# Slot 28 of the cross-attention: the transposes of the second half's tokens placed between the out-projection's groups, in one PSUM bank

**Profiler page.** How to read it: one execution, slowest core, us unless ns; L and a number is a source line. 1 busy time by engine, 2 the same in 40 slices (tenths; PEclk the granted TensorE clock), 3 DMA queues, 4 the chain that set the end, 5 groups by cost and what they waited for, 6 DMA issues and landing times.

```text
span 1344.8 us, 18685 instructions
## 1 busy us (share of the span) xinstructions
PE 1248.6 (93%) x6496; PEld 932.5 (69%) x6496; DVE 968.0 (72%) x1770; ACT 736.6 (55%) x1454; POOL 674.4 (50%) x535
## 2 busy tenths in 40 slices
PE   6997899999998989999999899999998999999996
PEld 5875677767776664444465447888887888888874
DVE  3785798999899997788665756655555675666676
ACT  5479898989998881121133234544453444444441
POOL 4128988888898860221751135534343453333331
PEclk9999899999999999999999999999998999999999
DMA  5004100122220024001300012222211122111110
GB/s 176 16 26 143 67 27 25 36 91 87 87 71 1 1 84 107 16 8 62 150 24 16 16 47 87 87 71 70 72 66 61 58 86 78 63 64 63 48 48 32
DMA packets 37213, 81.98 MB, mean 61 GB/s; under 512 B 3808, under 2 KB 8160, under 8 KB 35200
## 3 DMA queue, kind: packets, MB, share of 16 engines
q1 hardware_dynamic: 37120, 80.79, 17.9%
HBM read 74.41 MB, written 6.36 MB: 60 GB/s over the span
## 4 chain that ended last, share of the span: by engine, by line
PE 71%; DVE 16%; ACT 5%; issue 5%; POOL 2%; DMA 1%; SPq 1%; DVEq 0%; POOLq 0%; ACTq 0%
PE psum L540 10%; PE psum L542 10%; PE psum L541 10%; PE psum L615 7%; PE psum L629 6%; PE psum L972 4%; DVE arena L1743 4%; PE psum L653 3%; PE psum L640 3%; ACT arena L1025 3%; PE psum L724 2%; PE psum L740 2%; PE psum L991 2%; PE psum L861 1%; PE psum L635 1%
## 5 line engine op out<-in xcount | busy, mean ns | idle before, releaser
L1464 POOL TENSOR_TENSOR arena<-arena 128x1024 f32<-128x1024 f32 x128 | 300.6, 2373 | 44.0 <-DVE arena L1743 43.9
L1400 POOL TENSOR_TENSOR w_split<-arena,w_split 128x512 fp32r<-128x512 f32 x128 | 168.1, 1333 | 280.2 <-ACT w_split L1025 280.2
L1743 DVE TENSOR_TENSOR_SCAN arena<-psum,arena 128x512 f32<-128x512 f32 x256 | 292.2, 1202 | 16.6 <-ACT psum L1025 16.6
L615 PEld LDWEIGHTS psum<-prm,arena 128*128 128x128 f32 x1024 | 118.7, 142 | 111.9 <-issue 63.3
L1025 ACT ACTIVATE psum<-arena,amat 128x508 f32<-128x508 f32 x256 | 173.3, 709 | 30.4 <-DVE arena L1743 29.4
L615 PE MATMUL psum<-prm,arena 128*128 128x128 f32 x1024 | 148.9, 280 | 39.9 <-DVE arena L1743 36.3
L1025 ACT ACTIVATE arena<-psum,ssmC 128x256 f32<-128x256 f32 x448 | 177.4, 484 | 10.7 <-PE psum L615 10.7
L1025 ACT ACTIVATE arena<-arena 128x512 f32<-128x512 f32 (+2 forms) x86 | 64.1, 749 | 210.0 <-DVE arena L2035 209.1
L1025 ACT ACTIVATE arena<-psum,prm 128x512 f32<-128x512 f32 (+1 forms) x130 | 91.2, 708 | 150.3 <-PE psum L542 71.7
L629 PE MATMUL psum<-prm,arena 128*128 128x128 f32 x1024 | 133.9, 273 | 0.1
L629 PEld LDWEIGHTS psum<-prm,arena 128*128 128x128 f32 x1024 | 116.8, 141 | 0.4 <-ACT arena L1025 0.3
(11 more groups left out here) (234 smaller groups left out, 2566.4 us busy)
## 6 DMA issues: line engine op xcount, KB each, us to landing
arena<-wq SPq DMA_DIRECT2D x64, 256.0 KB, 2.6
arena<-wo SPq DMA_DIRECT2D x64, 256.0 KB, 3.0
arena<-bc_scratch SPq DMA_DIRECT2D x8, 1024.0 KB, 5.0
arena<-win SPq DMA_DIRECT2D x16, 256.0 KB, 3.7
v_keep<-row SPq DMA_DIRECT2D x16, 256.0 KB, 2.1
arena<-v_keep SPq DMA_DIRECT2D x1, 4096.0 KB, 12.9
arena<-xT SPq DMA_DIRECT2D x8, 256.0 KB, 6.7
x_tok<-wv SPq DMA_DIRECT2D x1, 2048.0 KB, 7.7
```

The lines of the kernel that those rows point to most:

```text
L615: last = nc.tensor.transpose(hT[:, c, b % 2, e, :], hst[:, (2 * k + e) % 4, b * L:(b + 1) * L], ident)
L1400: gp.tensor_tensor(out_, whole, hi.bitcast(F32), ALU.subtract).then_inc(done, 1)
L1464: gp.tensor_tensor(bu[:, i % 4, :, :], dtu[:, (2 * j + e) % 4, :].unsqueeze(1).to_broadcast([P, NG, HT]), Brep[:, q * NG:(q + 1) * NG, :], ...
L1743: v.tensor_tensor_scan(hst[:, i % 4, :], decay_bank(i), bu[:, (k // NG * 2 + e) % 4, k % NG, :], 0.0, ALU.mult, ALU.add).then_inc(S.scan_d ...
```

**Starting point.**

| | before |
|---|---|
| time, median of 3 | 1346.36 us (1346.12 to 1351.07) |
| profiled execution, its own time | 1346.63 us |
| its span | 1344.8 us |
| TensorE busy | 1248.6 us (93%) |
| VectorE, ScalarE, GpSimd busy | 72%, 55%, 50% |
| mean granted TensorE clock | 0.986 |

**Task.**

```python
def _layernorm(x, axis=-1, eps=1e-05):
    m = jnp.mean(x, axis=axis, keepdims=True)
    v = jnp.var(x, axis=axis, keepdims=True)
    return (x - m) / jnp.sqrt(v + eps)
...
    def _L1_xattn_ref(query, kv, Wq, bq, Wkv, bkv, Wo, bo):
        HID = 512
        NHEAD = 32
        NKV = 8
        HDIM = 128
        G = NHEAD // NKV
        B, L, _ = query.shape
        Lk = kv.shape[1]
        scale = jnp.asarray(1.0 / np.sqrt(HDIM), query.dtype)
        q = (query @ Wq + bq).reshape(B, L, NKV, G, HDIM)
        k_, v_ = jnp.split(kv @ Wkv + bkv, 2, axis=-1)
        k = k_.reshape(B, Lk, NKV, HDIM)
        v = v_.reshape(B, Lk, NKV, HDIM)
        scores = jnp.einsum('blkgd,bmkd->bkglm', q, k) * scale
        attn = jax.nn.softmax(scores, axis=-1)
        o = jnp.einsum('bkglm,bmkd->blkgd', attn, v).reshape(B, L, NHEAD * HDIM)
        return o @ Wo + bo
...
    # x and ctx_4096: (8, 128, 512) float32; the five other sub-layers are not touched
    x = _layernorm(x + _L0_attn_ref(x, ...))
    x = _layernorm(x + _L0_xattn_ref(x, ctx_4096, ctx_4096))
    x = _layernorm(x + _L0_ffn_ref(x, ...))
    x = _layernorm(x + _L1_attn_ref(x, ...))
    x = _layernorm(x + _L1_xattn_ref(x, ctx_4096, Wq, bq, Wkv, bkv, Wo, bo))
    x = _layernorm(x + _L1_ffn_ref(x, route_w, A, Bw))
```

**Modification.** In slot 28 turn 0 stays behind the scores; turns 1 to 3 now stand behind the first, second and third group of the out-projection, and the query projection comes last in the slot. All turns use bank 0, so a turn waits for the rest of the one before it. ScalarE, VectorE and GpSimd take up the same order: the copies of the probabilities and of the attention output, and their rests, come between those of the turns, and the split of the weights for a later query projection goes to the end of the slot.

```diff
--- before.py
+++ after.py
@@ -36,6 +36,7 @@
 OUT_AT = 86
 VAL_AT, VAL_STEP = 5, 5
 ROUTED_FROM = 40
+TURNING = 28
 
 
 UNITS = [(_m, _h) for _h in range(2) for _m in range(MD)]
@@ -898,7 +899,9 @@
             def turn_half(h, b, bk):
                 gb = h * HB + b
                 pe.wait_ge(S.x_done, lnc(3, gb))
-                if b >= 2:
+                if h and b:
+                    pe.wait_ge(S.x4_lo, gb)
+                elif b >= 2:
                     pe.wait_ge(S.x4_lo, gb - 1)
                 for k in range(KD):
                     last = nc.tensor.transpose(bank[bk][:, k * P:(k + 1) * P], x_tok[:, gb, k * P:(k + 1) * P], ident)
@@ -972,13 +975,10 @@
                         last = mm(bank[1][:, j * P:(j + 1) * P], qT[:, v % 2, j, b * L:(b + 1) * L],
                                   KT[:, v % NKV, gb * L:(gb + 1) * L], start=True, stop=True)
                     last.then_inc(S.s_ps, 1)
-                    if s == (NKV - 1) * HB:
-
-                        for i in range(HB):
-                            if i == 0:
-                                pe.wait_ge(S.p_rest, s - 1)
-                            turn_half(1, i, (2, 0)[i % 2])
-                    query(v + 1, b)
+                    if s == TURNING:
+                        turn_half(1, 0, 0)
+                    else:
+                        query(v + 1, b)
                 if 1 <= s <= NU * HB:
                     pe.wait_ge(S.p_norm, s)
                     if s >= 2:
@@ -1010,7 +1010,12 @@
                         last = mm3(bank[4 + rb][:, :], [osp[:, e, r % 3, j * P:(j + 1) * P] for e in range(2)],
                                    [wos[:, e, (rv * GQ + j) % 8, :] for e in range(2)],
                                    start=(rv % NKV == 0 and j == 0), stop=(rv % NKV == NKV - 1 and j == GQ - 1))
-                    last.then_inc(S.op_ps, 1)
+                        if j == GQ - 1:
+                            last.then_inc(S.op_ps, 1)
+                        elif s == TURNING:
+                            turn_half(1, j + 1, 0)
+                    if s == TURNING:
+                        query(v + 1, b)
                 for rb, step, bk in routed_at(s):
                     if rb < HB:
                         pe.wait_ge(S.p_rest, s)
@@ -1349,18 +1354,20 @@
                 if s < NU * HB:
                     act.wait_ge(S.p_es, s + 1)
                     av(pe_[:, s % 2, :], pe_[:, s % 2, :], ACT.Exp, scale=SQ).then_inc(S.p_exp, 1)
-                    if s == (NKV - 1) * HB:
-                        for i in range(HB):
-                            turned_half(1, i, (2, 0)[i % 2])
-                    query_out(v + 1, b)
-                    split_q((v + 1) * GQ + b + 3)
-                    split_o(s)
+                    if s == TURNING:
+                        turned_half(1, 0, 0)
+                    else:
+                        query_out(v + 1, b)
+                        split_q((v + 1) * GQ + b + 3)
+                        split_o(s)
                 if 1 <= s <= NU * HB:
                     r = s - 1
                     act.wait_ge(S.t_ps, r + 1)
                     if r >= 2:
                         act.wait_ge(S.av_ps, r - 1)
                     av(p_hi[:, r % 2, :], bank[2][:, :], ACT.Identity).then_inc(S.t_sb, 1)
+                if s == TURNING:
+                    turned_half(1, 1, 0)
                 if 2 <= s < NU * HB + 2:
                     r = s - 2
                     rv, rb = r // HB, r % HB
@@ -1370,10 +1377,17 @@
 
                     av(osp[:, 0, r % 3, :], bank[3][:, :], ACT.Identity,
                        bias=pc("bv")[:, rv % NKV:rv % NKV + 1]).then_inc(S.o_hi, 1)
+                if s == TURNING:
+                    turned_half(1, 2, 0)
+                    split_o(s)
+                    turned_half(1, 3, 0)
                 if s < 2:
                     act.wait_ge(S.val_in, 32)
                     act.wait_ge(S.d_out, B)
                 value_high(s)
+                if s == TURNING:
+                    query_out(v + 1, b)
+                    split_q((v + 1) * GQ + b + 3)
                 for rb, step, bk in routed_at(s):
                     if step in (0, 2):
                         routed(rb, step, bk)
@@ -1562,11 +1576,14 @@
 
             for s in range(SLOTS):
                 if s < 2 * NKV * HB:
-                    rest_q(s + 7)
+                    if s != TURNING:
+                        rest_q(s + 7)
                     rest_of(wos[:, 1, s % 8, :], wo_sb[:, s % 3, :], wos[:, 0, s % 8, :], S.wo_hi, s + 1, S.wo_lo)
                     rv, rb = s // HB, s % HB
                     rest_of(vsl[:, 1, s % 2, :], V[:, (rv // NKV) * HB + rb, (rv % NKV) * P:(rv % NKV + 1) * P],
                             vsl[:, 0, s % 2, :], S.vs_hi, s + 1, S.vs_lo)
+                    if s == TURNING:
+                        rest_q(s + 7)
                 for b in range(B):
                     if s == (0 if b < HB else (NKV - 1) * HB) + b % HB:
                         bias(b, 2 * B + b, "bo")
@@ -2078,13 +2095,17 @@
             for s in range(SLOTS):
                 if s < NU * HB:
                     soft_a(s)
-                    if s == (NKV - 1) * HB:
-                        for b in range(HB):
-                            x_rest(1, b, (2, 0)[b % 2])
+                    if s == TURNING:
+                        x_rest(1, 0, 0)
+                        turned_rest_p(s - 1)
+                        x_rest(1, 1, 0)
+                        o_rest(s - 2)
+                        x_rest(1, 2, 0)
+                        x_rest(1, 3, 0)
                     soft_b(s)
-                if 1 <= s <= NU * HB:
+                if 1 <= s <= NU * HB and s != TURNING:
                     turned_rest_p(s - 1)
-                if 2 <= s <= NU * HB + 1:
+                if 2 <= s <= NU * HB + 1 and s != TURNING:
                     o_rest(s - 2)
                 if 4 <= s < NU * HB + 4:
                     r = s - 4
```

**After the run.** Run time stayed within half a per cent, down by 0.16%.

| | before | after |
|---|---|---|
| time, median of 22 | 1346.69 us (1342.85 to 1351.07) | 1344.2 us (1342.1 to 1349.46) |
| after to before | | 0.9984, 95% interval 0.9977 to 0.999 |
| profiled execution, its own time | 1346.63 us | 1342.66 us |
| its span | 1344.8 us | 1340.9 us |
| mean granted clock | 0.986 | 0.988 |

The changed kernel is faster by 0.16% (0.10% to 0.23%). The predicted time was 1344.2 us, between 1341.6 and 1347.6 us.

A forecast was written before the change was run, and what follows sets the result against it. TensorE was taken to bound the kernel; in slot 28, 4.5 us, three 2.1 us periods and the projection give 13.6 us, plus a 0.3 us wait: 2.3 us less than 16.2. Predicted 1344.2 us, between 1341.6 and 1347.6 us.

The forecast's parts named there:

- TensorE bounds the kernel: Whole kernel: TensorE works without a gap in ordinary attention slots, so its idle and slow time in slot 28 can be won.
- turn 1 starts about 4.5 us after the scores: Slot 28: turn 1 cannot start before turn 0's rest, about 4.5 us after the scores, as before the change.
- three periods of 2.1 us and the query projection: Slot 28: after turn 1's start, three one-bank periods of 2.1 us and a 2.8 us projection, giving 13.6 us in all.
- the next query waits some 0.3 us: After slot 28: the next query waits some 0.3 us for the delayed eviction.
- the sum: Slot 28 and the next query's wait: 16.2 - 13.9 = 2.3 us less, all on TensorE's path.
- the change fills the waits with the output projection: Slot 28: output projection and p transposes fill TensorE's waits of 2.60 and 1.41 us; no work is removed.
- only if the clock holds: Slot 28: the 2.3 us gain needs the clock to hold through idle pieces of 1.5 us and three of about 0.9.
- priced its loss before at 2.4 us: Slot 28 before: clock at 0.50 after the waits, estimated to cost 1.6 us on the projection, 0.8 us on two turns.
- the clock might fall all the same: Slot 28: turns and projection run at 1.2 GHz, chain plus projection grow some 4 us, 1348 us; chance of slower 0.03.

**Why the prediction was right.**

The main cause: TensorE's granted clock stays at 1.00 through slot 28, the step of the cross-attention that the change rearranges, instead of falling to 0.50 behind a wait of 2.60 us. The slot takes 13.69 us instead of 16.20; 2.03 us of that is the same work done in less busy time (12.19 to 10.16 us), 0.48 us is less idle time (4.01 to 3.53 us). What shows it is the old kernel with fifteen useless matmuls in its two waits: nothing useful was moved, its slot took 13.92 us at a clock of 1.00, and it ran in 1344.11 us against 1344.2 us for the changed kernel and about 1346.7 us for the one before. The mean granted clock of whole executions goes the same way: 0.9847 before (average of 25 executions), 0.9866 after (22) and 0.9866 with the filled waits (12).

A turn, below, is the transposing of one batch's tokens: four transposes on TensorE, ScalarE's copy out of PSUM, VectorE's rest. There are four, 0 to 3.

- **That TensorE bounds the kernel, so that its idle and slow time in the slot can be won.** Right: the slot lost 2.51 us and the kernel 0.16%, about 2.2 us (1.3 to 3.1).
- **That turn 1 starts about 4.5 us after the scores, with which the slot opens, then come three periods of 2.1 us and the query projection, 13.6 us in all.** Right term by term: 4.52 us, periods of 2.14 and 2.13 us, 2.05 us to the projection, 2.85 us for it. The chain is one PSUM bank's: the transposes, a copy of 0.60 us, a rest of 0.69 us. With two banks the slot took 10.62 us; with one bank and the turns left in their old place it took 20.14 us. The change is thus a sum of a part that costs and a part that wins more.
- **That the next query waits some 0.3 us.** Right: the next slot takes 7.76 us instead of 7.48. The two slots together are 2.23 us shorter, where the sum had 2.3.
- **That the change fills the waits with the output projection.** This is what the change does, but not what most of the gain is. It is a swap: the one-bank chain makes new waits as fast as the moved work fills old ones, and idle time hardly moves. The prediction had the clock as a condition of the sum ("only if the clock holds") and priced its loss before at 2.4 us, 1.6 on the projection and 0.8 on two turns, from nine matmuls of 512 columns set against 24 that include short transposes. Busy time puts it at 2.0 us, four fifths of the gain; filling the two waits took 2.28 us off the old slot, 1.70 on the projection and 0.59 ahead of it.
- **That, on the other side, the clock might fall all the same, some 4 us more: 1348 us.** It did not fall in the trace: four waits of 1.20, 0.81, 0.80 and 0.71 us (1.5 and three of about 0.9 were expected), and a clock of 1.00. Where it was made to fall, the price was lower. With the changed order altered so that the first wait is 2.60 us again, the clock fell to 0.50, but only for some 3 us, and the slot took 14.91 us: 1.22 us more, not 4. Only one turn, the value product and one group of the out-projection ran at half rate; the clock was back before the other turns and the query projection, the longest piece of work there. A fall that lasts through the whole changed slot was not measured.

That prediction and median agree to the last digit is luck: single executions of the changed kernel lie between 1342.1 and 1349.46 us. The stated range, 1341.6 to 1347.6 us, holds the time before as well, so it is the terms of the sum, found again in the trace, that bear the mechanism out, and not the range.

The Trainium skill bears on this: its page "TensorE: Matmul & The Clock Gate", section "A second HAM failure mode: psum-queue depth-cycling", describes a kernel in which small idle times of TensorE between groups of matmuls, from cycling PSUM banks, make the clock swing between its two levels. The trace of the changed kernel shows no such swing: the clock stays at 1.00 through its four waits, which come from one bank used again and not from cycling through several.

Open: what separates the waits behind which the clock falls from the others. In the traces of slot 28 it fell behind waits of 2.60 us (twice) and 3.04 us, and once behind 1.41 us, and held behind 1.20 us and less. Length alone does not decide: in the trace of the kernel before, a wait of 1.41 us ahead of an earlier query projection left the clock at 1.00, and behind a wait of 1.36 us in a part that no run changed it held in the trace of the kernel before and fell in that of the changed one. So that the clock holds in slot 28 of every execution of the changed kernel is not shown; the averages of the clock say that it falls less there than before.

**What to carry to other kernels.**

Split a stage that got faster into idle and busy time of the engine that bounds it: if busy time fell for the same instructions, look at the granted clock before giving the gain to the overlap. A wait of TensorE can cost its length and then a slow stretch behind it, so cutting one long wait into short ones can gain even where their sum hardly changes (here 4.01 to 3.53 us), and filling the waits with matmuls whose product is thrown away tests this with one more kernel. One trace shows one execution, and the clock can differ in the next: set the mean granted clock of many executions beside it. Going down to one PSUM bank to make room for a new order had its own price, 3.07 us in the slot, more than the whole change won there (2.51): look first for a second bank that is free by then.

**What the runs showed of the hardware.**

With only the first of the old kernel's two waits filled, the clock fell to 0.50 within 0.6 us behind the second, a wait of 1.41 us that followed ten filled-in matmuls and two turns at full clock: the matmuls of 512 columns behind it start 0.43 us apart. With five matmuls in that wait too they start 0.23 us apart at 1.00. These are single traces, and a wait of 1.36 us in a part that no run changed was followed by a fall in the trace of the changed kernel and by none in that of the kernel before.
